# Reordering the last rounds of a two-layer graph network: high parts first in each product, one product in another bank, the output sum in two halves

**Profiler page.** The page is one execution under the profiler, slowest core; times in us unless marked ns, Lnnn a source line. Parts: engine busy times, 40 slices in busy tenths (PEclk is TensorE's granted clock), DMA queues, the critical chain, the costliest instruction groups (busy, mean ns, idle before and its releaser), DMA issues.

```text
span 487.2 us, 10987 instructions
## 1 busy us (share of the span) xinstructions
PE 478.2 (98%) x3268; PEld 442.4 (91%) x3268; DVE 416.5 (85%) x1328; ACT 381.2 (78%) x991; POOL 322.8 (66%) x505
## 2 busy tenths in 40 slices
PE   8799999999999999999999999999999999999996
PEld 8689999999999999999999999999999999999985
DVE  5998888898888898888898888899888889888876
ACT  4877888887788887788887788787778788778862
POOL 3887766667766666876667776666776666777533
PEclk9999999999999999999999999999999999999999
DMA  8534553344553344554344454335454434440001
GB/s 270 163 34 77 99 95 94 56 72 75 97 96 92 71 54 75 97 97 92 73 53 82 88 97 93 81 44 94 76 97 94 91 41 89 77 75 23 24 23 43
DMA packets 48725, 39.75 MB, mean 82 GB/s; under 512 B 10816, under 2 KB 48064, under 8 KB 48704
## 3 DMA queue, kind: packets, MB, share of 16 engines
q1 hardware_dynamic: 48704, 39.50, 42.7%
HBM read 27.27 MB, written 8.39 MB: 73 GB/s over the span
## 4 chain that ended last, share of the span: by engine, by line
PE 95%; DVE 3%; ACT 1%; issue 0%; POOL 0%; DVEq 0%; POOLq 0%
PE bank L1106 81%; PE bank L1203 6%; PE bank L1167 3%; PE bank L1161 3%; PE bank L1129 1%; DVE stats L793 0%; ACT g L554 0%; DVE h_lo L716 0%; DVE gT_lo L716 0%; DVE stats L1032 0%; ACT h L570 0%; DVE q L1040 0%; PE bank L1238 0%; PE bank L1239 0%; PE bank L1240 0%
## 5 line engine op out<-in xcount | busy, mean ns | idle before, releaser
L373 POOL TENSOR_TENSOR h_lo<-h,h_hi 128x512 fp32r<-128x512 f32 x29 | 37.6, 1297 | 70.9 <-ACT h_hi L576 70.9
L1106 PE MATMUL bank<-W_hi,gT_hi 128*128 128x256 f32 x256 | 72.4, 283 | 0.3 <-DVE gT_lo L716 0.3
L1106 PE MATMUL bank<-W_lo,gT_hi 128*128 128x256 f32 x256 | 72.4, 283 | 0.0
L1106 PE MATMUL bank<-W_hi,gT_lo 128*128 128x256 f32 x256 | 72.4, 283 | 0.0
L716 DVE TENSOR_TENSOR uT_lo<-bank,uT_hi 128x512 fp32r<-128x512 f32 x32 | 22.1, 691 | 45.4 <-ACT uT_hi L542 45.4
L538 ACT ACTIVATE gT_hi<-bank 128x512 fp32r<-128x512 f32 x63 | 37.9, 602 | 26.6 <-PE bank L1203 26.6
L554 ACT ACTIVATE g<-g 128x512 f32<-128x512 f32 x64 | 40.4, 632 | 20.6 <-DVE g L737 20.6
L1106 PE MATMUL bank<-Wab_hi,hT_hi 128*128 128x512 f32 x124 | 51.5, 416 | 1.1 <-DVE hT_lo L759 1.1
L737 DVE SCALAR_TENSOR_TENSOR g<-bank,Dn,b_bc 128x512 f32<-128x512 f32 x64 | 48.0, 751 | 4.6 <-PE bank L1106 1.8
L1106 PEld LDWEIGHTS bank<-W_hi,gT_hi 128*128 128x128 f32 x256 | 49.0, 191 | 2.1 <-issue 0.7
L1106 PE MATMUL bank<-W_hi,uT_hi 128*128 128x512 f32 x128 | 50.5, 395 | 0.0
(11 more groups left out here) (149 smaller groups left out, 1735.5 us busy)
## 6 DMA issues: line engine op xcount, KB each, us to landing
x_s<-x SPq DMA_DIRECT2D x32, 256.0 KB, 2.8
xT_s<-xT SPq DMA_DIRECT2D x32, 256.0 KB, 3.0
adjT_s<-adjT SPq DMA_DIRECT2D x32, 256.0 KB, 2.8
out<-y SPq DMA_DIRECT2D x31, 256.0 KB, 2.2
mean_bc<-mean_row SPq DMA_DIRECT2D x29, 128.0 KB, 6.3
WabT_raw<-WabT SPq DMA_DIRECT2D x2, 256.0 KB, 4.4
W2T_raw<-W2T SPq DMA_DIRECT2D x1, 512.0 KB, 6.0
W1T_raw<-W1T SPq DMA_DIRECT2D x1, 512.0 KB, 6.2
```

The lines of the kernel that those rows point to most:

```text
L373: pool.tensor_tensor(h2_lo[:, :, :], h2[:, :, :], h2_hi[:, :, :].bitcast(F32), ALU.subtract).then_inc(h2_lo_ready, 1)
L1106: i = pe.matmul(out_[:, 0:rhs.shape[-1]], lhsT, rhs, start=n == 0, stop=n == len(pairs) - 1)
```

**Starting point.**

- time, median of 3 runs: 489.12 us (488.98 to 489.62)
- the profiled execution's own time: 489.18 us
- its span: 487.2 us
- PE (TensorE matmul) busy: 478.2 us, 98% of the span
- DVE (VectorE) busy: 416.5 us, 85%
- ACT (ScalarE) busy: 381.2 us, 78%
- POOL (GpSimd) busy: 322.8 us, 66%
- chain that ended last, by engine: PE 95%, DVE 3%, ACT 1%
- granted TensorE clock: 9 or more tenths in all 40 slices

**Computes.**

```python
h = relu(layernorm(x))                                   # layer 1
agg = (adj @ h) / max(rowsum(adj), 1e-6)
x = x + relu(concat([x_in_h, agg]) @ W.T)                # x_in_h is h
h = relu(layernorm(x))                                   # layer 2
# hypergraph_conv(z, adj, Wk, bk): H = (adj != 0), w = adj[first row]
#   Dn = 1 / (H @ w);  Be = 1 / H.sum(nodes)
#   Dn * (H @ (Be * (H.T @ (z @ Wk.T)))) + bk
g = layernorm(relu(hypergraph_conv(h, adj, W1, b1))) * gamma + beta   # 512 hidden
y = hypergraph_conv(g, adj, W2, b2) + h
x = x + y
```

**Patch.** All of it is in the functions of the last rounds. In `y_half`, and in the last rounds' forms of `q_raw`, `uT` and `hidden`, the matmuls that read only high parts come first, behind a wait for the high part alone, and those that read a low part come last, behind the wait for it. The product with W2 of the last graph but one (z1) exchanges its two banks (6 and 7), and its first half is issued ahead of the second half of the transposes of g. On VectorE, `gT_low(z1, 0)` and `h2_low(z2)` move forward, `stats_3(1)` goes ahead of the last graph's second `gT_lo`, and z1's output sum `final_y` is split into two halves that stand on either side of `q_low(1)`.

```diff
--- before.py
+++ after.py
@@ -150,7 +150,10 @@
         ps_R = [bank[1], bank[2]]
         ps_A = [bank[4], bank[7]]
         ps_gT = [bank[c][:, :].rearrange("p (o n) -> p o n", o=HC) for c in (0, 1)]
-        ps_q = [bank[7], bank[6]]
+        def ps_q(g):
+
+            return [bank[6], bank[7]] if isinstance(g.round, int) and g.off == B - 2 else [bank[7], bank[6]]
+
         ps_mean, ps_cb = bank[6][:, 0:F], bank[5][:, 0:F]
         ps_V_first, ps_Q_first = [bank[2], bank[3]], [bank[5], bank[6]]
 
@@ -729,7 +732,7 @@
 
             def final_q(g, c):
                 dve.wait_ge(q_ready, g.count(NC, c + 1))
-                dve.scalar_tensor_tensor(out=q[:, c, :], in0=ps_q[c][:, 0:F], scalar=rstd3[:, c:c + 1],
+                dve.scalar_tensor_tensor(out=q[:, c, :], in0=ps_q(g)[c][:, 0:F], scalar=rstd3[:, c:c + 1],
                                          in1=cb_bc[:, :], op0=ALU.mult, op1=ALU.add).then_inc(qf_ready, 1)
 
             def conv1(g_, c):
@@ -1037,11 +1040,20 @@
             def final_q_last(c):
                 dve.wait_ge(rstd_last_ready, c + 1)
                 dve.wait_ge(q_ready, z2.count(NC, c + 1))
-                dve.scalar_tensor_tensor(out=q[:, c, :], in0=ps_q[c][:, 0:F], scalar=rstd_last_s[:, c:c + 1],
+                dve.scalar_tensor_tensor(out=q[:, c, :], in0=ps_q(z2)[c][:, 0:F], scalar=rstd_last_s[:, c:c + 1],
                                          in1=cb_bc[:, :], op0=ALU.mult, op1=ALU.add).then_inc(qf_ready, 1)
 
             def q_low(c):
                 low_half(q_hi_ready, z2.count(NC, c + 1), q_last_lo[:, c, :], q[:, c, :], q_last_hi[:, c, :], q_lo_ready)
+
+            def final_y_half(c):
+                if c == 0:
+                    dve.wait_ge(y_ready, z1.count(1))
+                    dve.wait_ge(ypart_ready, z1.count(1))
+                i = dve.scalar_tensor_tensor(out=y[z1.slot][:, c, :], in0=ps_y(z1)[c], scalar=Dn[z1.slot4][:, c:c + 1],
+                                             in1=y[z1.slot][:, c, :], op0=ALU.mult, op1=ALU.add)
+                if c == 1:
+                    i.then_inc(y_done, 1)
 
             def final_y_last(c):
                 dve.wait_ge(y_last_ready, c + 1)
@@ -1064,13 +1076,14 @@
                 dve.wait_ge(stats2_ready, z2.count(1))
                 aggr_2(z2)
                 conv1(z1, 1)
-                for c in range(NC):
-                    D_column(z2, c)
-                    A_low(z2, c)
+                D_column(z2, 0)
+                A_low(z2, 0)
+                gT_low(z1, 0)
+                D_column(z2, 1)
+                A_low(z2, 1)
                 D_rec(z2)
-                gT_low(z1, 0)
+                h2_low(z2)
                 D_n(z2)
-                h2_low(z2)
                 gT_low(z1, 1)
                 final_y(z0)
                 uT_low(z2)
@@ -1084,15 +1097,16 @@
                 stats_3(0)
                 dve.wait_ge(stats3_ready, 1)
                 aggr_3(0)
+                stats_3(1)
                 low_half(gT_hi_ready, z2.count(NC, 1), gT_lo[:, 1, :, :], ps_gT[1], gT_hi[:, 1, :, :], gT_lo_ready)
-                stats_3(1)
                 dve.wait_ge(stats3_ready, 2)
                 aggr_3(1)
                 final_q_last(0)
                 q_low(0)
                 final_q_last(1)
+                final_y_half(0)
                 q_low(1)
-                final_y(z1)
+                final_y_half(1)
                 final_y_last(0)
                 final_y_last(1)
 
@@ -1113,6 +1127,16 @@
 
             def part(c):
                 return slice(c * P, (c + 1) * P)
+
+            def high_first(out_, lhs_hi, rhs_hi, rhs_lo, low_pairs, low_ready, low_count):
+
+                for k in range(NC):
+                    pe.matmul(out_[:, 0:rhs_hi(k).shape[-1]], lhs_hi(k), rhs_hi(k), start=k == 0, stop=False)
+                    pe.matmul(out_[:, 0:rhs_lo(k).shape[-1]], lhs_hi(k), rhs_lo(k), start=False, stop=False)
+                pe.wait_ge(low_ready, low_count)
+                for n, (lhsT, rhs) in enumerate(low_pairs):
+                    i = pe.matmul(out_[:, 0:rhs.shape[-1]], lhsT, rhs, start=False, stop=n == len(low_pairs) - 1)
+                return i
 
             def w2_sums():
                 pe.wait_ge(w2_scaled, 1)
@@ -1177,8 +1201,6 @@
                     if c == 1:
                         if not g.plus(-1).exists:
                             pe.wait_ge(zT_ready, g2.count(1))
-                        elif g.last:
-                            pe.wait_ge(y_done, z0.count(1))
                         else:
                             pe.wait_ge(qf_ready, g.plus(-1).count(NC))
                     product(ps_w1(g)[c], three(
@@ -1204,17 +1226,50 @@
                 i.then_inc(gT_ready, 1)
 
             def y_half(g, k):
+                hi, lo = (q_last_hi, q_last_lo) if g.last else (q_hi, q_lo)
+                pe.wait_ge(q_hi_ready, g.count(NC, k + 1))
+                for c in range(NC):
+                    pe.matmul(ps_y(g)[c], A_hi[g.slot4][:, k, part(c)], hi[:, k, :], start=k == 0, stop=False)
+                    pe.matmul(ps_y(g)[c], A_lo[g.slot4][:, k, part(c)], hi[:, k, :], start=False, stop=False)
                 pe.wait_ge(q_lo_ready, g.count(NC, k + 1))
-                hi, lo = (q_last_hi, q_last_lo) if g.last else (q_hi, q_lo)
-                for c in range(NC):
-                    pairs = [(A_hi[g.slot4][:, k, part(c)], hi[:, k, :]), (A_hi[g.slot4][:, k, part(c)], lo[:, k, :]),
-                             (A_lo[g.slot4][:, k, part(c)], hi[:, k, :])]
-                    for n, (lhsT, rhs) in enumerate(pairs):
-                        i = pe.matmul(ps_y(g)[c], lhsT, rhs, start=k == 0 and n == 0, stop=k == 1 and n == 2)
+                for c in range(NC):
+                    i = pe.matmul(ps_y(g)[c], A_hi[g.slot4][:, k, part(c)], lo[:, k, :], start=False, stop=k == 1)
                     if k == 1 and g.last:
                         i.then_inc(y_last_ready, 1)
                 if k == 1 and not g.last:
                     i.then_inc(y_ready, 1)
+
+            def q_high_rows(g, c):
+                if g.last:
+                    pe.wait_ge(gT_last_hi_ready if c == 0 else gT_hi_ready, 1 if c == 0 else g.count(NC, 1))
+                else:
+                    pe.wait_ge(gT_hi_ready, g.count(NC, c + 1))
+                for o in range(HC):
+                    pe.matmul(ps_q(g)[c][:, 0:F], gT_hi[:, c, o, :], W2_hi[:, o, :], start=o == 0, stop=False)
+                    pe.matmul(ps_q(g)[c][:, 0:F], gT_hi[:, c, o, :], W2_lo[:, o, :], start=False, stop=False)
+
+            def q_low_rows(g, c):
+                pe.wait_ge(gT_lo_ready, g.count(NC, c + 1))
+                for o in range(HC):
+                    i = pe.matmul(ps_q(g)[c][:, 0:F], gT_lo[:, c, o, :], W2_hi[:, o, :], start=False, stop=o == HC - 1)
+                i.then_inc(q_ready, 1)
+
+            def uT_last():
+                pe.wait_ge(h2_hi_ready, z2.count(1))
+                for f in range(NC):
+                    i = high_first(ps_uT(z2)[:, f, :], lambda k: h2_hi[:, k, part(f)],
+                                   lambda k: A_hi[z2.slot4][:, k, :], lambda k: A_lo[z2.slot4][:, k, :],
+                                   [(h2_lo[:, k, part(f)], A_hi[z2.slot4][:, k, :]) for k in range(NC)],
+                                   h2_lo_ready, z2.count(1))
+                i.then_inc(uT_ready, 1)
+
+            def hidden_last():
+                pe.wait_ge(uT_hi_ready, z2.count(1))
+                pe.wait_ge(y_done, z0.count(1))
+                for c in range(NC):
+                    high_first(ps_w1(z2)[c], lambda f: uT_hi[:, f, part(c)], lambda f: W1_hi[:, f, :], lambda f: W1_lo[:, f, :],
+                               [(uT_lo[:, f, part(c)], W1_hi[:, f, :]) for f in range(NC)],
+                               uT_lo_ready, z2.count(1)).then_inc(w1out_ready, 1)
 
             def QV(g):
                 pe.wait_ge(hT_lo_ready, g.count(1))
@@ -1246,12 +1301,9 @@
                 if c == 0:
                     if not g.plus(-1).exists:
                         pe.wait_ge(w2_ready, 1)
-                    if g.plus(1).exists:
-                        pe.wait_ge(A_lo_ready, g.plus(1).count(NC))
-                    else:
-                        pe.wait_ge(qf_ready, z1.count(NC))
+                    pe.wait_ge(A_lo_ready, g.plus(1).count(NC))
                 pe.wait_ge(gT_lo_ready, g.count(NC, c + 1))
-                product(ps_q[c], [
+                product(ps_q(g)[c], [
                     pair for o in range(HC) for pair in (
                         (gT_hi[:, c, o, :], W2_hi[:, o, :]), (gT_hi[:, c, o, :], W2_lo[:, o, :]),
                         (gT_lo[:, c, o, :], W2_hi[:, o, :]))]).then_inc(q_ready, 1)
@@ -1309,16 +1361,23 @@
                 y_half(z0, 0)
                 g_transposed(z1, 0)
                 y_half(z0, 1)
+                pe.wait_ge(conv1_ready, z1.count(NC))
+                q_high_rows(z1, 0)
+                q_low_rows(z1, 0)
```

(16 more changed lines are left out.)

**Predicted.** TensorE paces the whole span, but a chain across engines decides the last 21 us, where only waits can be saved. Gains of 0.56 + 0.04 + 0.27 = 0.87 us off 489.12 gave 488.25 us, range 487.8 to 488.8.

**Outcome.** Run time stayed within half a per cent, down by 0.22%.

| | before | after |
|---|---|---|
| time, median of 13 runs each | 489.24 us (488.81 to 489.67) | 488.14 us (487.75 to 488.72) |
| ratio after to before | | 0.9978, 95% interval 0.9971 to 0.9985 |
| span of the profiled execution | 487.2 us | 486.7 us |
| PE busy | 478.2 us, 98% | 478.1 us, 98% |
| DVE busy | 416.5 us, 85% | 417.3 us, 86% |

The account below looks back on a forecast made before the run.

Parts of the forecast that it names:

- The likeliest case: Whole kernel: a time within 0.2% of the kernel before, chance 0.54; faster by over 0.2% had 0.41, slower 0.05.
- A h on h_hi: Last graph, TensorE: A h starts when h_hi is ready, so the hidden product starts at 472.2 instead of 472.77, 0.56 us.
- W2's first product filling the 0.58 us wait: TensorE, ahead of z1's second transposes: W2's first half fills the 0.58 us wait, counted within the 0.56 us.
- High-first W2 in the last graph: Last graph's W2: frees TensorE by about 1 us more, nearly all off the path as VectorE has little idle time.
- The order of the statistics: VectorE, last graph: the new order of stats_3 gives some 0.04 us.
- The halves of the last graph but one's y: VectorE's end: half of z1's y runs in 0.49 us of idle time ahead of q_last_lo; 0.27 us counted.
- The way to the other side: W2's first half, waiting for gT_lo, delays the second transposes beyond h_hi; gT_hi about 1 us later, 490.2 us.

**Why the time fell by 1.1 us, and where the prediction was right and wrong.**

Positions in this section are counted from the start of the last graph's second A product, which lies ahead of all that was changed, or compared from there; one trace of each kernel is read. A h is the product of A with the last graph's h, and h_hi and h_lo are that operand's high and low parts; the hidden product and W2 follow it; z1 and z2 are the last graph but one and the last. The main cause is that A h and the hidden product of the last graph no longer wait for low parts before their first matmul: VectorE's conversion of the transposes of g (gT_hi), with which the end of the last graph begins, came 0.72 us earlier, of 1.27 us at the end of the span. A h's low matmuls cannot start before h_lo lands, and the first of them now starts at 5.47 us, where the whole of A h started before; but the four high ones, at a pace of 0.12 us, are done by then, which brings the product behind A h 0.46 us forward. The hidden product gains the other 0.15 us of its 0.61, as it no longer waits for uT_lo; this part was read from the traces and not taken back alone. With A h alone put back behind h_lo, the last y ended 0.50 us later (the kernel took 488.56 us, against 488.14 with the whole change).

VectorE's new order at the end is the second cause: put back alone, it cost 0.34 us at the last y (488.76 us). The last graph's W2 on high parts shows no gain of its own in the traces, but much of both hangs on it: put back alone behind gT_lo, it cost 0.66 us at the last y (488.56 us), as TensorE then holds up VectorE. The times of these three kernels lie within their noise of one another, and the changed kernel was not run again beside them: the kernel before stood at 489.43 us there and at 489.24 beside the changed one. The sizes are therefore those of the traces.

- **The time.** 488.25 us was predicted, within 487.8 to 488.8; 488.14 was measured, 0.22% below before. The likeliest case was put just inside 0.2%, and the median came out just outside; the interval, 0.15 to 0.29%, holds both sides. That the time came out within 0.11 us is in part luck: the predicted gain of 0.87 us was taken off 489.12, the median of three runs, while the kernel before stood at 489.24 in the thirteen; the gain was 1.10 us, and 1.27 in the traces, of which 0.16 us arose where the prediction had no term.
- **A h on h_hi, 0.56 us: right in its mechanism, too small in size.** The prediction said that A h would start when h_hi lands, wait briefly for h_lo, and put the hidden product 0.56 us earlier. A h started 0.63 us earlier, and the hidden product 0.61 us earlier. The prediction took the 3.09 us from A h to the hidden product for the work of 24 matmuls; the last 0.14 us of it or so, by their pace of 0.12 us, were a wait for uT_lo, which ended 0.06 us before the hidden product started. That wait is gone: the hidden product now follows W2 without a gap, and the step from its first matmul to its second fell from 0.33 to 0.22 us. So gT_hi came 0.72 us earlier in all.
- **W2's first product filling the 0.58 us wait ahead of the transposes of the last graph but one: this step failed.** It was named as part of that gain. With that product alone put back behind the transposes the wait returned, 0.63 us, and the kernel took 488.19 us; the hidden product and the last y were within 0.01 us of their places. Conversely, with the wait filled but A h behind h_lo, TensorE sat idle for 0.82 us behind the transposes. In either order the same work of TensorE stands ahead of A h, and A h's low matmuls cannot start before VectorE's h_lo lands, at about 5.4 us in every trace: they stood at 5.47 us with the product moved and at 5.51 with it put back. The wait was moved to other places ahead of h_lo.
- **High-first W2 in the last graph "nearly all off the path": this step failed.** The prediction took VectorE, busy from gT_hi to q, as the only limit. In the kernel before that was so: W2's second product had ended at 481.46 us of the profile, 0.16 us ahead of VectorE's second q, which did not wait for it. But the same change shortens VectorE's part and moves its gT_lo behind the second statistics, and TensorE's last products became nearly as late as VectorE's: in the changed kernel TensorE's product ahead of the last one ended at 482.46 us of the profile, and the last one started at 482.49, when the last q's high part had landed (482.44). With W2 alone waiting for gT_lo again, VectorE waited 0.49 us for TensorE, and of the gain of 1.11 us at the last y 0.66 was lost. The TensorE time that it frees was also put too high: counted from gT_hi, the product behind W2 came 0.49 us earlier than before the change, not about 1 us. Whether high-first W2 would be off the path with the statistics in the old order was not tried.
- **The order of the statistics, 0.04 us: too small.** From gT_hi to the first q it was 3.55 us before and 3.40 after, 0.15 us. The aggregate directly behind its statistics started 0.72 us after their start; with gT_lo in between it started 0.59 us after the start of gT_lo.
- **The halves of the last graph but one's y, one of them in VectorE's idle time, 0.27 us: about right.** From the second q_last_lo to the last y it was 1.15 us before and 0.92 after, 0.23 us. The reason given, that TensorE's last low matmuls must still come, holds: in the profile after, they started at 483.07 us and the last y at 483.39, 0.10 us after the second half of z1's y ended, so half of that sum is hidden and TensorE is the next limit.
- **Not foreseen: 0.16 us behind the last y.** The span ends 2.43 us after the last y instead of 2.59; with VectorE's old order put back it was 2.63 again. Before, and in that kernel, the issue of the last graph's first store stood 0.05 us behind that of z1's store and took 0.47 us; with z1's sum finished earlier there are 0.21 us between the two, and it took 0.34 us. What lengthens an issue close behind another is not shown. The Trainium skill, page "Perfetto Trace Analysis", section "DMA Instruction — HWDGE (DVE, Sync)", says that the sequencer is free for its next instruction only after the descriptors of the one before are generated. The trace agrees in the order: with VectorE's old order put back, z2's first y ended at 483.48 us of the profile, the issue ahead at 483.49, and the next began at 483.54.
- **The way to the other side** (W2's first product holding up the transposes beyond h_hi, for a time of 490.2 us) did not come. The transposes did start 0.99 us later, at 4.09 instead of 3.10 us, but TensorE still sat idle for 0.15 us behind them, waiting for h_hi, and VectorE's q of the last graph but one started at 8.09 instead of 8.42 us.

That TensorE sets the pace is no guide in such a stretch: it was busy for 98% of the span before and after. The Trainium skill, page "Perfetto Trace Analysis", section "Identifying the Most-Contended Engine", says that the matmul busy share is not a good measure of how close a kernel is to its roofline, since matmuls are pipelined. Here it did not show the gain either: TensorE was busy for 478.2 us before and 478.1 after, with 1.1 us between the times.

**What to carry to other kernels.**

Where an operand is split into a high and a low part, let the product start on the high part and wait for the low one only before the matmuls that read it: that, not the filling of idle slots, moved the chain here. Filling an idle slot of TensorE bought nothing here, as the work put there was done before the last operand came in either order; before counting such a slot, ask what the engine waits for next. When several small reorderings go in together, look for the engine that becomes the limit next, since undoing one alone cost up to 0.66 us at the last y, out of a gain of 1.11 there.

**What was not expected of the hardware.**

A VectorE aggregate that reads the output of the instruction directly ahead of it started 0.72 us after the start of that instruction; a 128x512 subtraction that does not read it started 0.58 us after the start of the same kind, and the aggregate 0.59 us after the start of that subtraction, so separating the two saved about 0.13 us. A store's issue that began 0.05 us behind the end of another took 0.47 us in both kernels where that happened, and one 0.21 or 0.22 us behind took 0.34 us in the other four. And the load of the first weights varied between executions: the conversion of its first half began at 5.9 us in the profile of the kernel before and at 7.3 in that of the changed one, so two spans can differ by most of the effect sought, and the last rounds are to be compared from a common point.
